# An eight-core attention and expert block: the opening is reordered, ScalarE takes over normalisation and two DMA issues, and zero products are spread between the opening's steps

## The diff under test

- The SyncE queue loads the first rows and keys, then the rows of tiles 1 to 3 and the constants; then it stacks tile 0's queries and low keys. Keys of tiles 1 to 3 come after that. The values of tile 0 come in two parts.
- ScalarE issues the two DMAs that stack tile 0's high keys, after making q_hi and k_hi of tile 0 (queries first).
- VectorE normalises tile 0 directly after its moments, makes q_lo before k_lo, and takes the moments of tiles 1 to 3 after that. Tiles 1 to 3 are normalised by ScalarE, with a scale and an offset that GpSimd makes in two small products. Before, VectorE did that, two of the three times between maxima.
- VectorE instead of GpSimd zeroes the query stack of tile 1; GpSimd fills tile 1's key stack earlier.
- The zero products are 28 at first, 8 after q_hi, 6 after k_lo, 4 after the constants, and then 4 instead of 6 in the filling iterations, with 4 more in iteration 0.

```diff
--- before.py
+++ after.py
@@ -45,7 +45,7 @@
 
 
 TURNED = (2, 3, 0, 1)
-AWAKE = (24, 6)
+AWAKE = (28, 8, 6, 4)
 
 
 def f32(ap):
@@ -71,6 +71,8 @@
         half = sb("half", [P, 1])
         warm = sb("warm", [P, 1])
         nothing = sb("nothing", [P, L], F32R)
+        minus = sb("minus", [P, TILES])
+        shift = sb("shift", [P, TILES])
         vals = sb("vals", [P, TILES, KT, HEADS_TILE, VW])
         xin = sb("xin", [P, TILES, L])
         knat = sb("knat", [P, TILES, L])
@@ -142,6 +144,7 @@
         rows_in = [sem(f"rows_in{t}") for t in range(TILES)]
         k_in = [sem(f"k_in{t}") for t in range(TILES)]
         vals_in = [sem(f"vals_in{t}") for t in range(TILES)]
+        more_vals_in = sem("more_vals_in")
         ws_in = [sem(f"ws_in{i}") for i in range(STAGE_RING)]
 
         half_set = sem("half_set")
@@ -155,6 +158,8 @@
         mv_done = sem("mv_done")
         veps_done = sem("veps_done")
         rstd_done = sem("rstd_done")
+        minus_done = sem("minus_done")
+        shift_done = sem("shift_done")
         xn_done = sem("xn_done")
         q_hi_done = sem("q_hi_done")
         q_lo_done = sem("q_lo_done")
@@ -264,19 +269,24 @@
                 sp.wait_ge(k_hi_done, t + 1)
                 sp.dma_start(slot(ks, 0, t), rows(k_hi, t)).then_inc(k_stacked[t], 16)
                 sp.dma_start(slot(ks, 1, t), rows(k_hi, t)).then_inc(k_stacked[t], 16)
+                stack_low_keys(t)
+
+            def stack_low_keys(t):
                 sp.wait_ge(k_lo_done, t + 1)
                 sp.dma_start(slot(ks, 2, t), rows(k_lo, t)).then_inc(k_stacked[t], 16)
 
             sp.dma_start(xin[:, 0], by_row(x_rows[:, 0])).then_inc(rows_in[0], 16)
             sp.dma_start(knat[:, 0], qk_stack[:, 0::SLOTS_D, 1].rearrange("g p l -> p g l"))\
                 .then_inc(k_in[0], 16)
-            sp.dma_start(consts[:], eye_marks).then_inc(consts_in, 16)
             for t in range(1, TILES):
                 sp.dma_start(xin[:, t], by_row(x_rows[:, t])).then_inc(rows_in[t], 16)
+            sp.dma_start(consts[:], eye_marks).then_inc(consts_in, 16)
+            stack_queries(0)
+            stack_low_keys(0)
+            sp.dma_start(vals[:, 0, :, 0:JOBS], v_cols[:, 0, :, 0:JOBS]).then_inc(vals_in[0], 16)
+            for t in range(1, TILES):
                 sp.dma_start(knat[:, t], k_stack[t - 1, 0::SLOTS_D]).then_inc(k_in[t], 16)
-            stack_keys(0)
-            stack_queries(0)
-            sp.dma_start(vals[:, 0], v_cols[:, 0]).then_inc(vals_in[0], 16)
+            sp.dma_start(vals[:, 0, :, JOBS:], v_cols[:, 0, :, JOBS:]).then_inc(more_vals_in, 16)
             stack_keys(1)
             stack_queries(1)
             sp.dma_start(router_sb[:], router).then_inc(gates_in, 16)
@@ -309,6 +319,13 @@
                 pool.tensor_tensor(rstd[:, first:end], mv[:, first:end, 1], half[:].broadcast_to([P, end - first]),
                                    ALU.pow).then_inc(rstd_done, 1)
 
+            def offsets():
+
+                pool.tensor_scalar(minus[:, 1:], mv[:, 1:, 0], -1.0, None, ALU.mult).then_inc(minus_done, 1)
+                pool.wait_ge(minus_done, 1)
+                pool.wait_ge(rstd_done, 2)
+                pool.tensor_tensor(shift[:, 1:], minus[:, 1:], rstd[:, 1:], ALU.mult).then_inc(shift_done, 1)
+
             def low_keys(t):
                 pool.wait_ge(k_hi_done, t + 1)
                 pool.tensor_tensor(k_lo[:, t, :], knat[:, t, :], f32(k_hi[:, t, :]), ALU.subtract).then_inc(k_lo_done, 1)
@@ -341,6 +358,7 @@
             pool.wait_ge(half_set, 1)
             pool.memset(f32(nothing[:]), 0.0).then_inc(nothing_set, 1)
             ones(0)
+            ones(1)
             pool.memset(f32(mt2[:]), 0.0).then_inc(mt_zero, 1)
             deviation(0, 1)
             pool.memset(f32(ident3[:]), 0.0).then_inc(ident_zero, 1)
@@ -348,9 +366,11 @@
             pool.wait_ge(consts_in, 16)
             pool.tensor_copy(ident3[:, 1, :], ident).then_inc(ident_done, 1)
             deviation(1, TILES)
+            offsets()
             for t in range(1, TILES):
-                ones(t)
-                zeros(t)
+                if t >= 2:
+                    ones(t)
+                    zeros(t)
                 low_keys(t)
                 low_queries(t)
             for it in range(0, STEPS):
@@ -370,6 +390,13 @@
                 act.wait_ge(k_in[t], 16)
                 act.copy(k_hi[:, t, :], knat[:, t, :]).then_inc(k_hi_done, 1)
 
+            def normalise(t):
+                act.wait_ge(shift_done, 1)
+                if t >= 2:
+                    act.wait_ge(q_lo_done, t - 1)
+                act.activation(xn[:, t % 2, :], xin[:, t, :], ACT.Identity, scale=rstd[:, t:t + 1],
+                               bias=shift[:, t:t + 1]).then_inc(xn_done, 1)
+
             def high_queries(t):
                 act.wait_ge(xn_done, t + 1)
                 act.copy(q_hi[:, t, :], xn[:, t % 2, :]).then_inc(q_hi_done, 1)
@@ -426,7 +453,14 @@
 
             act.wait_ge(half_set, 1)
             act.activation(warm[:], half[:], ACT.Exp)
-            for t in range(TILES):
+            high_queries(0)
+            high_keys(0)
+            act.wait_ge(k_hi_done, 1)
+            act.wait_ge(ks_ones, 1)
+            for n in range(2):
+                act.dma_start(f32(ks[n::SLOTS_D, 0:GROUPS, :]), f32(k_hi[:, 0, :])).then_inc(k_stacked[0], 16)
+            for t in range(1, TILES):
+                normalise(t)
                 high_keys(t)
                 high_queries(t)
             for it in range(FIRST, STEPS):
@@ -466,11 +500,9 @@
                 dve.wait_ge(stats_done, t + 1)
                 dve.bn_aggr(mv[:, t, :], stats[:, t, :]).then_inc(mv_done, 1)
 
-            def normalise(t):
-                dve.wait_ge(rstd_done, 1 if t == 0 else 2)
-                if t >= 2:
-                    dve.wait_ge(q_lo_done, t - 1)
-                dve.tensor_scalar(xn[:, t % 2, :], xin[:, t, :], mv[:, t, 0:1], rstd[:, t:t + 1],
+            def normalise_first():
+                dve.wait_ge(rstd_done, 1)
+                dve.tensor_scalar(xn[:, 0, :], xin[:, 0, :], mv[:, 0, 0:1], rstd[:, 0:1],
                                   ALU.subtract, ALU.mult).then_inc(xn_done, 1)
 
             def first_low_keys():
@@ -609,21 +641,18 @@
                     dve.wait_ge(hl_done, c - 1)
                 dve.tensor_tensor(hf[:, c % 2, :], su[:], wb[:], ALU.mult).then_inc(hf_done, 1)
 
-            dve.memset(f32(qs[:, 0:GROUPS, :]), 0.0).then_inc(qs_zero, 1)
+            for t in range(2):
+                dve.memset(f32(qs[:, t * GROUPS:(t + 1) * GROUPS, :]), 0.0).then_inc(qs_zero, 1)
             moments(0)
+            normalise_first()
+            first_low_queries()
             first_low_keys()
-            moments(1)
-            normalise(0)
-            first_low_queries()
-            moments(2)
-            moments(3)
-            normalise(1)
+            for t in range(1, TILES):
+                moments(t)
             for it in range(FIRST, STEPS - 2):
                 for j in range(JOBS):
                     if attends(it + 2):
                         maxima(it + 2, j)
-                    if j == 1 and it < 0:
-                        normalise(it + 4)
                     if j == 1 and pair_at(it) is not None:
                         inverse(pair_at(it))
                         divided(pair_at(it))
@@ -736,6 +765,8 @@
                 pe.wait_ge(exp_done, JOBS * (s + 1))
                 if s % GROUPS == 0:
                     pe.wait_ge(vals_in[t], 16)
+                if s == 1:
+                    pe.wait_ge(more_vals_in, 16)
                 if s >= 1:
                     pe.wait_ge(summed_done, s)
                 for a in range(KT):
@@ -825,11 +856,16 @@
 
             pe.wait_ge(nothing_set, 1)
             keep_awake(AWAKE[0])
+            pe.wait_ge(q_hi_done, 1)
+            keep_awake(AWAKE[1])
+            pe.wait_ge(k_lo_done, 1)
+            keep_awake(AWAKE[2])
             pe.wait_ge(consts_in, 16)
+            keep_awake(AWAKE[3])
             for it in range(FIRST, STEPS):
                 both_scores(it, 0)
                 if it < 0:
-                    keep_awake(AWAKE[1])
+                    keep_awake(AWAKE[3])
                 if tile_at(it, ROUTED) is not None:
                     pe.wait_ge(qm_done, it + 1)
                     route(tile_at(it, ROUTED))
@@ -850,8 +886,8 @@
                     start_up(0)
                     turn_tokens(TILES - 2)
                 both_scores(it, 1)
-                if it < 0:
-                    keep_awake(AWAKE[1])
+                if it < 1:
+                    keep_awake(AWAKE[3])
                 if attends(it - 1):
                     bank7_read(it)
                     sums(it - 1)
```

## What the kernel has to compute

```python
def reference(x, ctx_2048, g_xattn, g_ffn, L0_xattn_gamma, L0_ffn_gate_w, L0_ffn_w_gate_proj, L0_ffn_w_up_proj, L0_ffn_w_down_proj):
    # x, ctx_2048: (64, 64, 256); 8 heads of 8 channels; 32 experts of width 96, top 8
    x = x + jnp.tanh(g_xattn[0]) * _L0_xattn_ref(_layernorm(x, axis=-1), ctx_2048, ctx_2048, L0_xattn_gamma)
    x = x + jnp.tanh(g_ffn[0]) * _L0_ffn_ref(_layernorm(x, axis=-1), L0_ffn_gate_w, L0_ffn_w_gate_proj, L0_ffn_w_up_proj, L0_ffn_w_down_proj)
    return x

def _L0_xattn_ref(q, k, v, gamma):      # attention over the last axis, heads are groups of 8 channels
    qk = jnp.einsum('bhdq,bhdl->bhql', qh, kh) * scale
    sm = jax.nn.softmax(qk, axis=-1)
    ret = jnp.einsum('bhql,bhdl->bhdq', sm, vh)
    ...
def _L0_ffn_ref(hidden_states, gate_w, w_gate_proj, w_up_proj, w_down_proj):
    router_logits = x @ gate_w.T
    masked_w, _count = _masked_routing(router_logits)     # top 8 of 32, softmax over the chosen
    h = jax.nn.silu(jnp.einsum('th,eih->tei', x, w_gate_proj)) * jnp.einsum('th,eih->tei', x, w_up_proj)
    out = jnp.einsum('tei,ehi->th', h * masked_w[:, :, None], w_down_proj)
```

## Baseline

| | |
|---|---|
| time, median of 3 runs | 198.76 us (196.53 to 199.08) |
| time of the profiled execution | 197.59 us |
| span of its slowest core (core 0) | 195.8 us |
| spans of the eight cores | 189.2 to 195.8 us |
| busy share over the span | TensorE 89%, VectorE 59%, ScalarE 48%, GpSimd 35% |
| chain that ended last, by engine | TensorE 74%, VectorE 13%, DMA 4% |

### Its profile

How to read it: one execution, slowest core, us unless ns; L and a number is a source line. 1 busy time by engine, 2 the same in 40 slices (tenths; PEclk the granted TensorE clock), 3 DMA queues, 4 the chain that set the end, 5 groups by cost and what they waited for, 6 DMA issues and landing times.

```text
span 195.8 us, 3492 instructions; the slowest of 8 cores (189.2 to 195.8 us)
## 1 busy us (share of the span) xinstructions
PE 173.4 (89%) x1288; PEld 139.6 (71%) x1288; DVE 114.8 (59%) x220; ACT 93.3 (48%) x180; POOL 69.2 (35%) x66
## 2 busy tenths in 40 slices
PE   7349989597988989995999999999999999999990
PEld 7338765254555556674988888888888888888890
DVE  3479577968988886644597335543334554333551
ACT  3211377478788787701455543354553345452210
POOL 5189303930860900001005543334554333551000
PEclk9955558879999999999799999999999999999999
DMA  3776999960031020000001322333220000000003
GB/s 67 215 216 173 286 351 338 359 187 9 3 113 48 5 80 3 2 0 3 0 2 35 130 80 80 99 111 114 80 80 3 0 0 0 0 3 2 0 2 109
DMA packets 9666, 16.59 MB, mean 85 GB/s; under 512 B 1328, under 2 KB 6064, under 8 KB 9648
## 3 DMA queue, kind: packets, MB, share of 16 engines
q1 hardware_dynamic: 9648, 16.36, 27.1%
HBM read 12.68 MB, written 0.52 MB: 67 GB/s over the span
## 4 chain that ended last, share of the span: by engine, by line
PE 74%; DVE 13%; DMA 4%; issue 3%; SPq 2%; ACT 2%; POOL 0%; ACTq 0%
PE bank L789 35%; PE bank L820 17%; PE bank L743 7%; DVE mt L491 6%; PE bank L687 6%; PE bank L674 3%; DMA knat<-in_qk_stack 3%; PE bank L720 2%; DVE on L503 1%; DMA qs<-q_lo 1%; PE bank L699 1%; PE bank L772 1%; DVE rec L496 1%; PE bank L751 1%; DVE y L667 1%
## 5 line engine op out<-in xcount | busy, mean ns | idle before, releaser
L337 POOL TENSOR_TENSOR w_lo<-ws,w_hi 128x768 fp32r<-128x768 f32 x24 | 44.8, 1866 | 54.4 <-ACT w_hi L409 53.9
L491 DVE TENSOR_REDUCE mt<-bank 128x2 fp32r<-128x512 f32 x64 | 40.9, 682 | 9.3 <-PE bank L687 9.0
L602 DVE TENSOR_TENSOR su<-sl,bank 128x512 f32<-128x512 f32 x24 | 16.5, 688 | 45.3 <-PE bank L789 44.9
L789 PE MATMUL bank<-xh,w_hi 128*128 128x512 f32 (+1 forms) x108 | 41.5, 384 | 0.0
L789 PE MATMUL bank<-xh,w_lo 128*128 128x512 f32 (+1 forms) x108 | 40.8, 378 | 0.0
L789 PE MATMUL bank<-xl,w_hi 128*128 128x512 f32 (+1 forms) x108 | 40.7, 377 | 0.0
L388 ACT ACTIVATE pr<-bank 128x512 f32<-128x512 f32 x64 | 34.9, 598 | 10.5 <-PE bank L699 9.6
L409 ACT CAST w_hi<-ws 128x768 fp32r<-128x768 f32 x18 | 15.0, 833 | 30.0 <-PE bank L820 30.0
L687 PE MATMUL bank<-ks,qs 32*128 32x256 f32 x128 | 20.9, 384 | 8.1 <-DMA qs<-q_lo 5.9
L820 PE MATMUL bank<-w_hi,hh 128*128 128x256 f32 x96 | 27.2, 283 | 0.0
L820 PE MATMUL bank<-w_hi,hl 128*128 128x256 f32 x96 | 27.1, 283 | 0.0
(11 more groups left out here) (81 smaller groups left out, 214.1 us busy)
## 6 DMA issues: line engine op xcount, KB each, us to landing
ws<-in_w_all SPq DMA_DIRECT2D x24, 384.0 KB, 3.3
vals<-in_v_cols SPq DMA_DIRECT2D x4, 512.0 KB, 6.0
ks<-k_hi SPq DMA_DIRECT2D x8, 128.0 KB, 3.7
qs<-q_hi SPq DMA_DIRECT2D x8, 128.0 KB, 2.9
xin<-in_x_rows SPq DMA_DIRECT2D x4, 128.0 KB, 4.1
ks<-k_lo SPq DMA_DIRECT2D x4, 128.0 KB, 3.6
qs<-q_lo SPq DMA_DIRECT2D x4, 128.0 KB, 3.4
out_rows<-y SPq DMA_DIRECT2D x4, 128.0 KB, 2.1
```

What stands on the lines that cost most here:

```text
L337: pool.tensor_tensor(w_lo[:, c % WEIGHT_RING, :], ws[:, c % STAGE_RING, :], f32(w_hi[:, c % WEIGHT_RING, :]), ALU.subtract).then_inc(w_lo_ ...
L491: dve.tensor_reduce(mt2[:, s % SCORE_RING, :, row], s_ps[(JOBS * s + j) % BANKS], AX_X, ALU.max, negate=True).then_inc(max_done, 1)
L602: dve.tensor_tensor(su[:], sl[:, c % 2, :], u_ps[c % GU_RING], ALU.mult).then_inc(su_done, 1)
L789: last = pe.matmul(ps[:, tokens], w[:, r, col], x[:, k, tokens], start=(k == 0 and w is w_hi and x is xh), stop=(k == KT - 1 and w is w_lo))
```

## Forecast, written ahead of the run

Bound taken: a serial opening, then VectorE and TensorE at half clock. Core 3's 190.1 us less 4 gives 186 us, plus perhaps 2 for the slowest core and 1.8 above its span: 190.0 us, range 186.5 to 195.5.

## Timing with the edit

Change in run time: -3.6%.

The changed kernel takes 191.99 us (median of 4 runs, 191.11 to 194.24), the kernel before 198.71 us beside it (196.53 to 199.08); the ratio is 0.964, interval 0.960 to 0.969. It is faster by 3.6%, and the time lies inside the predicted range, 2 us above the predicted 190.0 us. Ratios and intervals leave out the executions in the chip's slower state; medians and ranges take in every run.

What follows compares the result with a forecast made beforehand.

Steps and rivals of the forecast that it cites:

- The opening's chain: Serial chain up to the first score product: about 2.9 us of query-side waiting goes, first score at about 11.0 us, 1.6 us earlier.
- Iteration 0: First iteration behind the opening: expected to start about 4 us earlier, with the maxima of step 0 through some 3.5 us earlier.
- the expected 0.4 us: ScalarE in the opening: pays about 0.4 us for each of three normalisations, where it has slack.
- Taking the normalisation off VectorE: VectorE between the first maxima: the normalisation of 2.09 us goes, and a shorter one behind it.
- The clock near 2.4 GHz on most cores: TensorE in the opening: zero products leave no idle stretch over about 2 us, so the clock stays near 2.4 GHz.
- a core with an undisturbed clock: Whole kernel: such a core should end near 190.1 - 4 = 186 us, the slowest core perhaps 2 us behind.
- a second loss of the clock in attention: Strongest way to no gain: one core of eight still loses its clock in attention, keeping the chip at about 197 us.

## Review

### Why the prediction was right in its total and wrong in two of its steps

**The main cause.** The time fell because tile 0's chain starts earlier, not because of the zero products. That acts in two ways: the median core ends earlier, and the slowest core ends closer to it. In the profiled executions the median core ends 3.1 us earlier (191.1 to 188.0 us) and the slowest 6.5 us (195.8 to 189.3 us). With the new order and the old zero products the kernel took 0.975 of the time before; with the new zero products in the old order 0.998 (0.993 to 1.004), no change; with the order of loads and of tile 0's work alone 0.984 (0.972 to 0.995); the whole change gives 0.964. Part of what the earlier start brings is that VectorE gets its small work on router and gates done before GpSimd begins to split the expert weights. Moving only that work one iteration forward in the kernel before gave 0.987 (0.983 to 0.992). The split of the rest between the order, ScalarE's two issues and the zero products is not settled: the intervals overlap.

**The opening's chain, expected 1.6 us earlier: right, a little small.** The first score product moved from a median of 12.37 us over the cores to 10.47 us, 1.9 us. Iteration 0 was expected about 4 us earlier; its first transposed score moved from 22.3 to 17.8 us, 4.5 us. But the end of attention did not keep all of it: the last score product moved from 69.1 to 66.5 us (medians of the cores), 2.6 us. ScalarE paid 0.60 us for each normalisation that it took over, not the expected 0.4 us.

**Taking the normalisation off VectorE, counted as a part of that: wrong.** The prediction read 2.09 us between the first maxima as work that goes away. With that normalisation put back on VectorE the kernel took 191.40 us, the same as without it, and the operation took 0.40 us. The 2.09 us was contention with GpSimd, and the new order had already removed it from the first two of the three; the third still took 0.95 to 1.82 us, and the time did not show it. The Trainium skill, "GPSIMD Engine Reference", section "Specifications", says that GpSimd's memory interfaces are shared with VectorE and that the contention is with VectorE instructions that have two SBUF inputs or run in a two-port mode. The traces agree, though no run here tells the two kinds apart: two-input products and the normalisation stretch from 0.23 to 1.72 us and from 0.40 to 2.09 us, while the maxima, which read PSUM, keep 0.64 us each beside GpSimd's work.

**The clock near 2.4 GHz on most cores: wrong.** The prediction expected that the zero products would leave TensorE no idle stretch of more than about 2 us, and that the clock would then hold. The first came true, the second did not. The idle time of TensorE in front of the first score product shrank from 5.4 to 7.8 us to 0.8 to 2.0 us, and yet the six cores with 1.5 to 2.0 us of it fell to 1.2 GHz at 11 to 13 us. Those with 0.78 and 0.99 us kept the clock to 24 us, and lost it there while ScalarE waited 3.5 and 4.1 us for the gates. Nor did so short an idle stretch suffice: with the normalisation put back on VectorE, cores with 0.97 and 0.85 us of it fell at about 14 and 17 us, and one with 0.72 us did not fall. What decides it is open. The mean time at half clock between 12 and 46 us went only from 15.0 to 13.3 us. With the router and the gates loaded earlier in the changed kernel it was 16.0 us, more than in the kernel before, in an execution of 190.73 us: the gain does not rest on the clock. The low clock fits a total that was forecast too low: the prediction put a core with an undisturbed clock at 186 us, by taking 4 us off a core of the kernel before without a row for the 4 us, and the slowest 2 us behind it. The one core seen with such a clock (with the normalisation on VectorE) spans 183.6 us, and the eight cores of that execution have a median of 187.6 us.

**What made up for it: not foreseen.** The prediction took a second loss of the clock in attention for a threat to the gain. It was a cost of the kernel before. On its slowest core a product of 64 columns on VectorE took 1.72 us beside GpSimd's weight split, TensorE waited 1.7 us, and its clock fell to a mean of 0.81 from 36 to 45 us. The earlier opening removes that: all eight cores of the changed kernel do the product in 0.23 us. In the executions behind the ratios the slowest core ends 1.3 us behind the median one (median of 3), against 2.9 us in the kernel before (median of 10). So the predicted total was near partly by luck: a gain that was counted on, the clock, stayed away, and one that was not, the smaller distance of the slowest core, took its place.

### What to carry to other kernels

An operation on VectorE that takes five times its usual time may be a collision and not work, as the 2.09 us normalisation was, which took 0.40 us with GpSimd idle; before counting it as a saving, look at what GpSimd does in the same stretch and whether the collision survives the change. On eight cores the last one sets the time, so compare the spread of the cores as well as the median; a step that meets another engine's work only when the core runs late shows up there. Test filler products by themselves in the old order: here they shifted the stretch of low clock instead of removing it.

### What the runs showed of the hardware

More zero products put ahead of the scores did not shorten the time at 1.2 GHz: with them alone it was 19.8 us per core between 12 and 46 us, against 15.0 us without, although TensorE stood idle less. A core that idled longer, and fell at 8 to 11 us, was often back at 2.4 GHz by 15 to 21 us (five of eight cores with the new order and the old zero products, three of which fell again at 22 to 24 us and one at 48 us), where those that fell at 11 to 13 us in the changed kernel were still at half clock at 22 us. A load of 1.5 KB took from 3.0 to 8.0 us to land in one execution (cores 5 and 4), with 1.5 MB of loads issued behind it on every core.
